# One load for the tokens of both sequences, the vector columns loaded from ScalarE's queue, and identity matmuls regrouped ahead of the first projections

## The chip, the cores and the metric

The kernel runs on the 8 NeuronCores of one Trainium2 chip. Each core computes two of the sixteen sequences on its own and no core waits for another. The metric is the device time of one execution in microseconds, taken on the slowest core. Of each core the profile gives the span, from the first to the last instruction.

## The reference

Sixteen sequences of 112 tokens of 256 numbers go through two transformer blocks. The first block is layer norm, self-attention with 16 heads of 64, layer norm, attention to a context of 375 rows of 192 numbers, layer norm, and a gated feed-forward, each with its residual. The second block is attention to the same context with 16 heads of 16, then an output projection, layer norm, a feed-forward of 1024 with gelu, and residuals. All is 32-bit. Cut to the part around the change, the start of the first block:

```python
def _ln(x, g, b):
    m = jnp.mean(x, axis=-1, keepdims=True)
    v = jnp.var(x, axis=-1, keepdims=True)
    return (x - m) * jax.lax.rsqrt(v + EPS) * g + b
...
q = (xq @ Wq).reshape(B, N, HEADS, D_HEAD)      # xq = xc = _ln(x, g1, b1)
k = (xc @ Wk).reshape(B, S, HEADS, D_HEAD)
v = (xc @ Wv).reshape(B, S, HEADS, D_HEAD)
...
x = _attn(_ln(x, g1, b1), _ln(x, g1, b1), Wq1, Wk1, Wv1, Wo1, bo1) + x
```

## The kernel before

A core holds its B = 2 sequences with N = 112 tokens in the partitions (`x_tokens`, 112 x 2 x 256). Every engine has a program of its own, written out in order by hand, and semaphores are all that ties them together. Nothing schedules: the order of the source is the order on each engine. The stages are self-attention (a), context attention (b), gated feed-forward (c), the second attention (d) and the last feed-forward (e).

Products in full precision are made of three: each weight matrix is split into a rounded part (`_hi`, made by ScalarE, `weight_hi`) and a rest (`_lo`, made by VectorE or GpSimd, `weight_lo`), and so are the normed activations (`xT_hi` by ScalarE, `xT_lo` by VectorE). `split3` multiplies hi by hi, hi by lo and lo by hi.

The start of the program, which the change touches, goes so:
- SyncE (`sync_program`) issues the loads in one row: tokens of sequence 0 (`x0`), of sequence 1 (`x1`), the first quarter of Wq (`wq1a`), the vector columns (`consts`: gains, shifts and biases, 128 x 46, so 184 bytes for each partition), the first quarter of Wk, and the other weights.
- VectorE waits for `x0`, takes its statistics (L257, L260, L262), then waits for `x1` and takes those, and only then applies the norm to sequence 0 and to sequence 1 (L269). GpSimd makes the reciprocal root between them (L276).
- TensorE runs identity matmuls into a bank that nobody reads (`keep_clock`, L1298), turns sequence 0 (L290), runs more of them, turns sequence 1, and runs a third batch. Then it begins the projections of queries and keys (L222, L223, L227). An identity matmul in 32 bits is two matmul instructions in the trace, so that the three calls of 7, 2 and 8 stand there as 14, 4 and 16.
- ScalarE loads its table, then makes `xT_hi` of sequence 0 from the bank with gain and shift (L326, which needs `consts`), then the rounded part of `wq1a` (L395), then `xT_hi` of sequence 1. VectorE makes the unrounded `xT` beside it (L346) with the same columns. GpSimd makes the rest of `wq1a` (L416) from the rounded part. The first projection waits for that rest, for both sequences' `xT_hi` and `xT`, and, since TensorE runs its own row in order, for the third batch of identity matmuls.

The host lays `x` out sequence by sequence before, so one partition's tokens of the two sequences lie apart in memory.

Of the kernel before, what the change touches and what calls it, by code (L numbers as in the profile page):

```python
# [21 lines left out]
B = BATCHES // CORES  # L22
# [23 lines left out]
for _name, _tiles in VECTORS:  # L46
# [15 lines left out]

PIECES = {"q": [128, 4, KT, 256], "k": [128, 4, KT, 256], "v": [128, 2, KT, 512]}

LOADS = ["consts", "x0", "x1", *(f"w{n}1{c}" for c in "abcd" for n in "qk"), "wv1a", "wv1b", "ctx", "rows", "wk2", "wo1", "wv2", "wq2", "wo2",
         "bv", "wk3", "wv3", "wp", "wf", "w1", "w2", "wq3", "wo3"]


# [8 lines left out]
def semaphores(nc, ctx, k):  # L77
# [40 lines left out]
        "e_gate_mm e_gelu e_hh e_hl e_out_mm e_y_mm")  # L118
    k.loaded = {w: ctx.enter_context(nc.semaphore(f"{w}_in")) for w in LOADS}

# [126 lines left out]
def norm_stats(nc, dve, k, r, b, n=1):  # L247

    at, src = 3 * (B * CHAIN[r] + b), k.y if r == 4 else k.x
    for i in range(n):  # L250
        if r == 0:
            dve.wait_ge(k.loaded[f"x{b + i}"], 16)
        elif r == 4:
            dve.wait_ge(k.y_rows, b + i + 1)
        else:
            dve.wait_ge(k.x_done, B * (r - 1) + b + i + 1)
        nc.vector.bn_stats(k.ln_st[:, b + i, :], src[:, b + i, :]).then_inc(k.ln_step, 1)  # L257
    for i in range(n):
        dve.wait_ge(k.ln_step, at + i + 1)
        nc.vector.bn_aggr(k.ln_mv[:, b + i, :], k.ln_st[:, b + i, :]).then_inc(k.ln_step, 1)  # L260
    dve.wait_ge(k.ln_step, at + 2 * n)
    nc.vector.tensor_scalar(k.ln_ve[:, b:b + n], k.ln_mv[:, b:b + n, 1], EPS, None, ALU.add).then_inc(k.ln_step, n)  # L262
# [16 lines left out]
def norm_turn(nc, pe, k, r, b):  # L279

    if r == 3:
        pe.wait_ge(k.x_done, 2 * B + b + 1)
        pe.wait_ge(k.d_v_out, NS + 2)
    else:
        pe.wait_ge(k.ln_normed, B * CHAIN[r] + b + 1)
        if r in (2, 4) and b:
            pe.wait_ge(k.ln_lo, B * r + b)
    src = k.x if r == 3 else k.xn
    for t in range(KT):
        ins = nc.tensor.transpose(norm_bank(k, r, b, t)[:, b * N:(b + 1) * N], src[:, b, t * 128:(t + 1) * 128], k.ident[0:N, 0:N])  # L290
    ins.then_inc(k.ln_turned, 1)
# [129 lines left out]
def sync_program(nc, sp, k, a, out):  # L421
    def load(name, dst, src):
        sp.dma_start(dst, src).then_inc(k.loaded[name], 16)

    for b in range(B):
        load(f"x{b}", k.x[:, b, :], a["x"][b])
    for i in range(4):
        load(f"wq1{'abcd'[i]}", k.raw1[0][:, i, :, :], a["wq1"][i])
        if i == 0:
            load("consts", k.consts[:, :], a["vectors"])  # L430
        load(f"wk1{'abcd'[i]}", k.raw1[1][:, i, :, :], a["wk1"][i])
    for i in range(2):
        load(f"wv1{'ab'[i]}", k.raw1[2][:, i, :, :], a["wv1"][i])
    load("ctx", k.ctx_raw[:, :, :, :], a["ctx"])
    load("wk2", k.raw2[1][:, :, :], a["wk2"])
    load("wv2", k.raw2[2][:, :, :], a["wv2"])
    load("rows", k.rows[:, :, :], a["rows"])
    load("wo1", k.wo1[:, :, :], a["wo1"])
    load("wq2", k.raw2[0][:, :, :], a["wq2"])
    load("wo2", k.wo2_raw[:, :, :], a["wo2"])  # L440
    load("bv", k.bv[:, :, :], a["bv"])
    sp.wait_ge(k.a_k_mm, U)
    load("wp", k.wp_raw[:, :, :], a["wp"])
    sp.wait_ge(k.a_v_mm, 2 * B)
    load("wf", k.wf_raw[:, :, :], a["wf"])
    sp.wait_ge(k.a_y_mm, B)
    load("wk3", k.wk3_raw[:, :, :], a["wk3"])
    load("wv3", k.wv3_raw[:, :, :], a["wv3"])
    sp.wait_ge(k.b_q_mm, U)
    load("w1", k.w1_raw[:, :, :], a["w1"])  # L450
    sp.wait_ge(k.b_v_mm, 2 * NS * B)
    load("wq3", k.wq3_raw[:, :, :], a["wq3"])
    load("wo3", k.wo3[:, :, :], a["wo3"])
    sp.wait_ge(k.b_k_mm, U * B)
    load("w2", k.w2_raw[:, :, :], a["w2"])
    for b in range(B):
        d_sync_stack(sp, k, b)
    for b in range(B):
        sp.wait_ge(k.x_done, 3 * B + b + 1)
        sp.dma_start(out[:, b, :], k.x[:, b, :]).then_inc(k.out_done, 16)  # L460
    sp.wait_ge(k.out_done, 16 * B)
# [602 lines left out]
def d_sync_stack(sp, k, b):  # L1064

    sp.wait_ge(k.d_kh_done, 2 * (b + 1))
    sp.wait_ge(k.d_kl_done, 2 * (b + 1))
    if b == 0:
        sp.wait_ge(k.x_done, 2 * B)
    else:  # L1070
        sp.wait_ge(k.c_value_mm, HT)
        sp.wait_ge(k.c_gate_mm, HT)
    for g in range(8):
        for r, part in enumerate((k.d_kh, k.d_kl)):
            at = 32 * (g // 2) + 16 * r
            sp.dma_start(f32(k.d_kk[b][at:at + 16, g % 2, :, :]), f32(part[16 * g:16 * g + 16, 2 * b:2 * b + 2, :])).then_inc(k.d_kk_in[b], 16)
# [218 lines left out]
def keep_clock(nc, k, bank, n):  # L1295

    for _ in range(n):
        nc.tensor.matmul(k.bank[bank][:, 0:128], k.ident[:, :], k.ident[:, :], start=True, stop=True)  # L1298


def act_table(nc, act, k, f):

    act.wait_ge(k.half_set, 1)
    nc.scalar.activation(k.warm[:, 0:1], k.half[0:1, 0:1], f)


def tensor_program(nc, pe, k):
    pe.wait_ge(k.ident_set, 2)
    keep_clock(nc, k, 7, 7)
    norm_turn(nc, pe, k, 0, 0)  # L1310
    keep_clock(nc, k, 7, 2)
    norm_turn(nc, pe, k, 0, 1)
    keep_clock(nc, k, 7, 8)

    for u in range(5):
        a_tensor_projections(nc, pe, k, u)
# [123 lines left out]
            e_tensor_out(nc, pe, k, e - 2)  # L1440


def scalar_program(nc, act, k):
    act_table(nc, act, k, ACT.Exp)
    norm_scalar(nc, act, k, 0, 0)
    weight_hi(nc, act, k, "wq1a")
# [127 lines left out]
def vector_program(nc, dve, k):  # L1574
    for b in range(B):
        norm_stats(nc, dve, k, 0, b)
# [135 lines left out]
def program(nc, a, out):  # L1712
    with ExitStack() as ctx:
        k = Core()
        place(nc, k)
        k.psum = ctx.enter_context(nc.psum_tensor("banks", [128, 8, 512], F32))
        k.bank = [k.psum[:, i, :] for i in range(8)]
        semaphores(nc, ctx, k)

        block = ctx.enter_context(nc.Block(no_gpsimd_drain=True))  # L1720

        @block.sync
        def _(sp):
            sync_program(nc, sp, k, a, out)

        @block.gpsimd
        def _(pool):
            pool_program(nc, pool, k)

        @block.scalar  # L1730
        def _(act):
            scalar_program(nc, act, k)

        @block.vector
        def _(dve):
            vector_program(nc, dve, k)

        @block.tensor
        def _(pe):
            tensor_program(nc, pe, k)  # L1740
# [4 lines left out]
def context_rows(w):  # L1745

    return np.stack([w[0:128], np.concatenate([w[128:C], w[128:C]])], axis=1)
# [37 lines left out]
def core_layout(x, context):  # L1785

    turned = np.zeros((128, B, 2, SP), np.float32)
    for b in range(B):
        turned[:, b, :, 0:S] = context_rows(context[b].T)
    return {"x": x, "ctx": turned}  # L1790


# [17 lines left out]
```

## Time and profile before

| | |
|---|---|
| median of 3 runs | 215.42 us (215.37 to 216.87) |
| the profiled execution | 215.86 us |
| its span on core 3, the slowest | 213.8 us |
| what lies around the span | 2.06 us |
| spans of the cores | 211.4 to 213.8 us |
| TensorE busy in the span | 201.4 us (94%) |

The profiled execution's time is the span of its slowest core and 2.06 us around it. In the rows below, a time at the start of a row is counted from the beginning of the span. The start of an instruction that waited for a load is the time at which that load was in.

### The profile page before, as it was taken

To read this page: it belongs to the slowest core of one execution; us is meant where nothing else is said; L and a number is where in the kernel's file an instruction comes from. 1 tells how busy PE (TensorE), PEld (TensorE's weight loads), DVE (VectorE), ACT (ScalarE), POOL (GpSimd) and SP (SyncE) were. 2 spreads that over 40 slices of the span, in tenths; PEclk is the share of its full clock that TensorE was granted. 3 is DMA by queue.
4 is the path that set the end of the run, shared out by engine and by line. 5 is a ranking of instruction groups with operands and counts; after the bars stand their busy time and mean duration, and the time that the engine had idled before them with its cause. 6 is when DMAs were issued, how large, how long until landed. Compare 5 with 4: busy or idle time off the path is not lost.

```text
span 213.8 us, 4700 instructions; the slowest of 8 cores (211.4 to 213.8 us)
## 1 busy us (share of the span) xinstructions
PE 201.4 (94%) x1746; PEld 168.2 (79%) x1746; DVE 139.3 (65%) x302; ACT 144.6 (68%) x403; POOL 76.6 (36%) x65
## 2 busy tenths in 40 slices
PE   6899998998999999999999999799999999989994
PEld 5899876876887878778787789699978666668993
DVE  1866568650558998975886776743358888596532
ACT  2646989927366988986885577444638989577661
POOL 2302649645740456644620152500049900011300
PEclk9999999999999999999999999999999999999998
DMA  4999999960300004000000730330122000000001
GB/s 76 301 313 324 289 345 325 300 221 0 98 3 0 0 0 167 34 3 0 0 3 2 273 124 5 80 65 0 35 62 51 3 0 3 2 5 0 3 0 43
DMA packets 5426, 19.01 MB, mean 89 GB/s; under 512 B 1134, under 2 KB 1708, under 8 KB 4252
## 3 DMA queue, kind: packets, MB, share of 16 engines
q1 hardware_dynamic: 5404, 18.72, 28.8%
q8 instruction: 14, 0.23, 0.5%
q14 instruction: 8, 0.07, 0.1%
HBM read 16.93 MB, written 0.23 MB: 80 GB/s over the span
## 4 chain that ended last, share of the span: by engine, by line
PE 75%; DVE 8%; ACT 7%; issue 6%; DMA 2%; POOL 1%; SPq 0%; DVEq 0%; POOLq 0%; ACTq 0%
PE banks L236 15%; PE banks L222 9%; PE banks L227 8%; PE banks L223 8%; PE banks L802 5%; PE banks L788 5%; PE banks L1139 4%; PE banks L774 4%; PE banks L1298 3%; PE banks L623 3%; PE banks L1124 2%; ACT a_probs L660 2%; DMA x_tokens<-in_x 2%; PE banks L1157 2%; DVE d_probsT L1261 2%
## 5 line engine op out<-in xcount | busy, mean ns | idle before, releaser
L866 ACT ACTIVATE b_probs<-banks,b_neg_max 112x375 f32<-112x375 f32 x32 | 18.1, 572 | 2.8 <-DVE b_neg_max L854 2.6
L276 POOL TENSOR_TENSOR ln_rstd<-ln_var_eps,minus_half 112x1 f32<-112x1 f32 (+1 forms) x7 | 4.3, 613 | 42.8 <-DVE ln_var_eps L262 42.8
L236 PE MATMUL banks<-ctxT,wk_hi 128*128 128x378 f32 x60 | 18.7, 366 | 0.3 <-ACT b_probs L866 0.3
L1242 ACT ACTIVATE d_probs<-banks,d_neg_max 112x375 f32<-112x375 f32 x32 | 18.1, 576 | 1.1 <-DVE d_neg_max L1230 1.1
L877 DVE TENSOR_SCALAR b_probs<-b_probs,b_rsums 112x375 f32<-112x375 f32 x32 | 17.2, 578 | 0.6
L236 PE MATMUL banks<-wv_hi,ctxT 128*126 128x512 f32 (+1 forms) x54 | 16.4, 364 | 0.0
L1298 PE MATMUL banks<-ident 128*128 128x128 f32 x80 | 14.5, 341 | 1.6 <-POOL ident L470 1.6
L1230 DVE TENSOR_REDUCE d_neg_max<-banks 112x2 f32<-112x750 f32 x16 | 14.9, 937 | 0.5 <-PE banks L1124 0.2
L854 DVE TENSOR_REDUCE b_neg_max<-banks 112x2 f32<-112x750 f32 x16 | 14.9, 932 | 0.3 <-PE banks L774 0.3
L1298 PEld LDWEIGHTS banks<-ident 128*128 128x128 f32 x80 | 13.2, 250 | 2.1 <-POOL ident L470 1.6
L826 ACT ACTIVATE b_k_hi<-banks 128x378 fp32r<-128x378 f32 x16 | 8.0, 500 | 9.9 <-PE banks L236 9.7
L831 DVE TENSOR_TENSOR b_k_lo<-banks,b_k_hi 128x378 fp32r<-128x378 f32 x16 | 8.8, 549 | 7.5 <-ACT b_k_hi L826 7.4
L1139 PE MATMUL banks<-ident,d_probs 112*126 112x112 f32 x96 | 12.2, 263 | 1.4 <-DVE d_probsT L1261 1.3
L236 PE MATMUL banks<-ctxT,wk_lo 128*128 128x378 f32 x40 | 13.4, 336 | 0.0
L1139 PEld LDWEIGHTS banks<-ident,d_probs 112*126 112x126 f32 x96 | 9.5, 140 | 4.9 <-issue 4.7
L802 PE MATMUL banks<-b_probsT,b_v 126*64 126x112 f32 x192 | 12.7, 267 | 0.1
L236 PEld LDWEIGHTS banks<-ctxT,wk_hi 128*128 128x128 f32 x60 | 9.9, 188 | 3.7 <-issue 2.6
L788 PE MATMUL banks<-ident,b_probs 112*126 112x112 f32 x96 | 12.6, 267 | 0.0
L236 PE MATMUL banks<-wv_lo,ctxT 128*126 128x512 f32 (+1 forms) x36 | 12.5, 356 | 0.0
L802 PEld LDWEIGHTS banks<-b_probsT,b_v 126*64 126x64 f32 x192 | 9.4, 136 | 3.4 <-issue 2.2
L416 POOL TENSOR_TENSOR wp_lo<-wp_raw,wp_hi 128x1024 fp32r<-128x1024 f32 x4 | 9.6, 2392 | 6.7 <-ACT wp_hi L395 6.7
L660 ACT ACTIVATE a_probs<-banks,a_neg_max 112x112 f32<-112x112 f32 x32 | 11.3, 432 | 1.0 <-DVE a_neg_max L650 1.0
(174 smaller groups left out, 632.1 us busy)
## 6 DMA issues: line engine op xcount, KB each, us to landing
wp_raw<-in_wp SPq DMA_DIRECT2D x1, 2048.0 KB, 20.9
w_raw<-in_w SPq DMA_DIRECT2D x2, 1024.0 KB, 7.5
wk_raw<-in_wk SPq DMA_DIRECT2D x5, 256.0 KB, 6.7
wq_raw<-in_wq SPq DMA_DIRECT2D x4, 256.0 KB, 6.3
wv_raw<-in_wv SPq DMA_DIRECT2D x2, 512.0 KB, 9.2
wk_raw<-in_wk SPq DMA_DIRECT2D x1, 1024.0 KB, 14.9
wv_raw<-in_wv SPq DMA_DIRECT2D x1, 1024.0 KB, 18.2
wo<-in_wo SPq DMA_DIRECT2D x1, 1024.0 KB, 21.8
```

The costliest lines, as they stand in the source:

```text
L222: nc.tensor.matmul(out, wh(t), xh(t), start=start and t == 0, stop=False)
L223: nc.tensor.matmul(out, wl(t), xh(t), start=False, stop=False)
L227: ins = nc.tensor.matmul(out, wh(t), xl(t), start=False, stop=stop and t == kt - 1)
L236: ins = nc.tensor.matmul(out, c if turned else w, w if turned else c, start=(i == 0), stop=(i == len(passes) - 1))
L660: ins = nc.scalar.activation(k.a_P[:, p, j, u, :], k.bank[2 * p + j][0:N, u * N:(u + 1) * N], ACT.Exp, bias=k.a_nm[:, p, j, u:u + 1], accu ...
L788: ins = nc.tensor.transpose(k.bank[4 + j][0:ST, s * N:(s + 1) * N], k.b_P[:, 2 * (w % B_BUFS) + j, ST * s:ST * (s + 1)], k.ident[0:N, 0:N])
L802: ins = nc.tensor.matmul(k.bank[6][64 * j:64 * j + 64, 0:N], k.b_v[:, s, h * DH:(h + 1) * DH], k.b_PT[:, w % 2, j, s * N:(s + 1) * N], sta ...
L866: nc.scalar.activation(k.b_P[:, 2 * (w % B_BUFS) + j, 0:S], k.bank[2 * p + j][0:N, 0:S], ACT.Exp, bias=k.b_nm[:, p, j:j + 1], accum_out=k. ...
L877: ins = nc.vector.tensor_scalar(at, at, k.b_rc[:, p, j:j + 1], None, ALU.mult)
L1139: ins = nc.tensor.transpose(k.bank[4 + j][0:ST, s * N:(s + 1) * N], k.d_P[:, i % 2, 2 * half + j, ST * s:ST * (s + 1)], k.ident[0:N, 0:N])
L1242: nc.scalar.activation(k.d_P[:, i % 2, 2 * half + j, 0:S], k.bank[2 * half + j][0:N, 0:S], ACT.Exp, bias=k.d_nm[:, half, j:j + 1], accum_o ...
L1298: nc.tensor.matmul(k.bank[bank][:, 0:128], k.ident[:, :], k.ident[:, :], start=True, stop=True)
```

## The change

The tokens of both sequences come in one load, for which the host lays them out token by token, so that a partition's 2 x 256 numbers lie together. The two waits on `x0` and `x1` become waits on the one load. The vector columns are no longer issued by SyncE behind `wq1a` but by ScalarE as its first instruction, ahead of its table load. The three batches of identity matmuls become 6, 2 and 9 calls, which are 12, 4 and 18 matmul instructions.

```diff
-LOADS = ["consts", "x0", "x1", *(f"w{n}1{c}" for c in "abcd" for n in "qk"), ...
+LOADS = ["consts", "x", *(f"w{n}1{c}" for c in "abcd" for n in "qk"), ...
...
         if r == 0:
-            dve.wait_ge(k.loaded[f"x{b + i}"], 16)
+            dve.wait_ge(k.loaded["x"], 16)
...
-    for b in range(B):
-        load(f"x{b}", k.x[:, b, :], a["x"][b])
+    load("x", k.x[:, :, :], a["x"])
     for i in range(4):
         load(f"wq1{'abcd'[i]}", k.raw1[0][:, i, :, :], a["wq1"][i])
-        if i == 0:
-            load("consts", k.consts[:, :], a["vectors"])
         load(f"wk1{'abcd'[i]}", k.raw1[1][:, i, :, :], a["wk1"][i])
...
 def tensor_program(nc, pe, k):
     pe.wait_ge(k.ident_set, 2)
-    keep_clock(nc, k, 7, 7)
+    keep_clock(nc, k, 7, 6)
     norm_turn(nc, pe, k, 0, 0)
     keep_clock(nc, k, 7, 2)
     norm_turn(nc, pe, k, 0, 1)
-    keep_clock(nc, k, 7, 8)
+    keep_clock(nc, k, 7, 9)
...
-def scalar_program(nc, act, k):
+def scalar_program(nc, act, k, a):
+    act.dma_start(k.consts[:, :], a["vectors"]).then_inc(k.loaded["consts"], 16)
     act_table(nc, act, k, ACT.Exp)
...
-    return {"x": x, "ctx": turned}
+    return {"x": x.transpose(1, 0, 2), "ctx": turned}
```

On SyncE, at the head of its program, the difference is this (`x_tokens` are the tokens, `vector_columns` the columns; a minus is the row before, a plus the row now):

```order
-L1722 UNCONDITIONAL_BRANCH
-L423 DMA x_tokens<-in_x 112x256 x2
+L1720 UNCONDITIONAL_BRANCH
+L423 DMA x_tokens<-in_x 112x512
 L423 DMA wq_raw<-in_wq 128x512
-L423 DMA vector_columns<-in_vectors 128x46
 L423 DMA wk_raw<-in_wk 128x512
```

Behind one token load now stand Wq's and Wk's first quarters, each with fewer loads ahead of it: one fewer for `wq1a`, two fewer for all that follows.

On TensorE, at the head of its program, this stood before (`ident` is the identity, `ln_out` the normed tokens; a 32-bit matmul is one row's count here and two in the trace):

```order
L1298 MATMUL banks<-ident 128x128 x7
L290 MATMUL banks<-ident,ln_out 128x112 x2
L1298 MATMUL banks<-ident 128x128 x2
L290 MATMUL banks<-ident,ln_out 128x112 x2
L1298 MATMUL banks<-ident 128x128 x8
L222 MATMUL banks<-xT_hi,wq_hi 128x224
```

And this stands there now:

```order
L1295 MATMUL banks<-ident 128x128 x6
L290 MATMUL banks<-ident,ln_out 128x112 x2
L1295 MATMUL banks<-ident 128x128 x2
L290 MATMUL banks<-ident,ln_out 128x112 x2
L1295 MATMUL banks<-ident 128x128 x9
L222 MATMUL banks<-xT_hi,wq_hi 128x224
```

One identity matmul has gone from ahead of the first turn to behind the second, and the count of all is as before.

## Rows read from the trace of the kernel before

**Rows 1.** The page: busy time, share of the span, instructions.

```profile
PE 201.4 (94%) x1746; PEld 168.2 (79%) x1746; DVE 139.3 (65%) x302; ACT 144.6 (68%) x403; POOL 76.6 (36%) x65
```

**Rows 2.** Spans of four of the cores, with mean granted clock.

```profile
core 0: 211.4 us, clock 1.000
...
core 3: 213.8 us, clock 0.997
...
core 6: 213.0 us, clock 1.000
core 7: 212.5 us, clock 1.000
```

**Rows 3.** Timeline of core 3: start, us, engine, line, instruction, [idle before, releaser].

```profile
0.75 0.86 SPq L423 DMA_DIRECT2D x_tokens<-in_x  x2
1.57 3.36 PE L1298 MATMUL banks<-ident 128*128 128x128 f32 x14 [1.57 <-POOL ident L470]
2.12 0.43 SPq L423 DMA_DIRECT2D vector_columns<-in_vectors  x1
3.44 0.43 DVE L257 BATCH_NORM_STATS2 ln_stats<-x_tokens 112x6 f32<-112x256 f32 x1 [3.44 <-DMA x_tokens<-in_x]
5.11 0.43 DVE L257 BATCH_NORM_STATS2 ln_stats<-x_tokens 112x6 f32<-112x256 f32 x1 [0.83 <-DMA x_tokens<-in_x]
6.32 0.63 PE L290 MATMUL banks<-ident,ln_out 112*128 112x112 f32 x2 [1.39 <-DVE ln_out L269]
7.13 0.89 ACT L326 ACTIVATE xT_hi<-banks,vector_columns 128x112 fp32r<-128x112 f32 x2 [4.90 <-DMA vector_columns<-in_vectors]
7.92 0.62 ACT L395 ACTIVATE wq_hi<-wq_raw 128x512 fp32r<-128x512 f32 x1
7.99 3.46 PE L1298 MATMUL banks<-ident 128*128 128x128 f32 x16
8.68 1.27 POOL L416 TENSOR_TENSOR wq_lo<-wq_raw,wq_hi 128x512 fp32r<-128x512 f32 x1 [2.01 <-ACT wq_hi L395]
11.21 0.35 PE L222 MATMUL banks<-xT_hi,wq_hi 128*128 128x224 f32 x1
```

**Rows 4.** Timeline of core 7, the same stretch.

```profile
2.82 0.43 DVE L257 BATCH_NORM_STATS2 ln_stats<-x_tokens 112x6 f32<-112x256 f32 x1 [2.82 <-DMA x_tokens<-in_x]
3.57 0.42 DVE L257 BATCH_NORM_STATS2 ln_stats<-x_tokens 112x6 f32<-112x256 f32 x1
4.87 0.64 PE L290 MATMUL banks<-ident,ln_out 112*128 112x112 f32 x2
6.00 1.96 PE L1298 MATMUL banks<-ident 128*128 128x128 f32 x16
8.74 1.26 POOL L416 TENSOR_TENSOR wq_lo<-wq_raw,wq_hi 128x512 fp32r<-128x512 f32 x1 [3.71 <-ACT wq_hi L395]
10.15 0.34 PE L222 MATMUL banks<-xT_hi,wq_hi 128*128 128x224 f32 x1 [2.19 <-POOL wq_lo L416]
```

**Rows 5.** Timeline of core 0, the same stretch.

```profile
3.03 0.43 DVE L257 BATCH_NORM_STATS2 ln_stats<-x_tokens 112x6 f32<-112x256 f32 x1 [3.03 <-DMA x_tokens<-in_x]
5.08 0.64 PE L290 MATMUL banks<-ident,ln_out 112*128 112x112 f32 x2 [0.15 <-DVE ln_out L269]
6.60 1.96 PE L1298 MATMUL banks<-ident 128*128 128x128 f32 x16
8.96 0.34 PE L222 MATMUL banks<-xT_hi,wq_hi 128*128 128x224 f32 x1 [0.40 <-POOL wq_lo L416]
```

**Rows 6.** Timeline of core 6: third identity batch, first projection.

```profile
7.91 2.82 PE L1298 MATMUL banks<-ident 128*128 128x128 f32 x16
10.49 0.35 PE L222 MATMUL banks<-xT_hi,wq_hi 128*128 128x224 f32 x1
```

**Rows 7.** Landing after issue on core 3, by tile: vector_columns, then wq_raw.

```profile
DMA to landing us min/median/max: 4.9/4.9/4.9
...
DMA to landing us min/median/max: 5.1/6.3/7.8
```

More of the change, by code:

```diff
@@ L63 @@
 PIECES = {"q": [128, 4, KT, 256], "k": [128, 4, KT, 256], "v": [128, 2, KT, 512]}
-LOADS = ["consts", "x0", "x1", *(f"w{n}1{c}" for c in "abcd" for n in "qk"), "wv1a", "wv1b", "ctx", "rows", "wk2", "wo1", "wv2", "wq2", "wo2",
+LOADS = ["consts", "x", *(f"w{n}1{c}" for c in "abcd" for n in "qk"), "wv1a", "wv1b", "ctx", "rows", "wk2", "wo1", "wv2", "wq2", "wo2",
          "bv", "wk3", "wv3", "wp", "wf", "w1", "w2", "wq3", "wo3"]
@@ L1731, in _ @@
         def _(act):
-            scalar_program(nc, act, k)
+            scalar_program(nc, act, k, a)
         @block.vector
```

## The prediction

> **What bounds the kernel now.** I read the page first. It shows TensorE busy for 94% of the span [rows 1], so what is left to gain is where TensorE stands still or does what nobody reads. Only the first 11 us are touched by the change. So the next view is the list of the cores' spans [rows 2], and beside it the start of the first projection in each core's timeline (L222) [rows 3 to 6]. It starts at 8.96 us on core 0, 10.15 on core 7, 10.49 on core 6 and 11.21 on core 3. The spans less these starts are 202.44, 202.35, 202.51 and 202.59 us. The starts lie 2.25 us apart, the rest of the program 0.24 us. Everything behind the first projection thus takes 202.5 us, whenever it begins, and no weight load is late for a start as early as 8.96. The kernel's time is therefore a sum of three: the first projection's start on the slowest core, 202.5 us, and the 2.06 us around the span. For the profiled execution it is 11.21 + 202.59 + 2.06 = 215.86. By the same sum the median of the runs, 215.42, is a slowest start of about 10.86, which 0.35 us of chance in the start explains.
>
> What ends last before that start differs from core to core. On core 3 it is TensorE's own third batch of identity matmuls: 16 of them from 7.99 on take 3.46 us and the first projection follows at once, while its last input, the rest of `wq1a`, was made by 8.68 + 1.27 = 9.95 [rows 3]. On cores 0 and 7 it is that rest (L416) after a wait of TensorE of 0.40 and 2.19 us [rows 4, 5]. The same 16 matmuls took 1.96 us there. So TensorE has two paces, and the reader should compare the four batches: 1.96 us on cores 0 and 7, 2.82 on core 6 (a change of pace inside the batch), 3.46 on core 3 [rows 3 to 6]. These are the levels of 2.4 and 1.2 GHz. The mean granted clock, 0.997 to 1.000 [rows 2], does not show it, so I go by the durations. What went ahead differs too: core 7 turned sequence 0 at 4.87, before its first batch had run out; core 0 waited 0.15 us; core 3 waited 1.39 us, with the first batch over at 1.57 + 3.36 = 4.93 [rows 3 to 5]. The cores that kept TensorE busy had the fast pace by the third batch.
>
> **One load for the tokens.** Before, sequence 0 is in at 2.82, 3.03 and 3.44 us; sequence 1 on core 3 only at 5.11, on core 7 by 3.57 [rows 3 to 5]. VectorE runs in order, so a late sequence 1 holds up the norm of sequence 0. That is why core 3 turns sequence 0 at 6.32, 2.88 us after its tokens were in, where cores 0 and 7 needed 2.05. With one load, in at a time X, the path from X to the first turn is those 2.05 us, and to the third batch 3.18 us (core 7, 6.00 less 2.82) to 3.57 us (core 0, 6.60 less 3.03). The trace has no load of 224 KB from the first place of the queue. X cannot well be under 2.82 to 3.44, since half of its bytes took that long. The upper bound is core 3's 5.11, when the second half was in. The load goes out whole at 0.75, where the second was issued some 0.4 us later (two in 0.86 us). I take 3.2 to 3.8 us, with 3.5 in the middle, since it is nearest to sequence 1 on core 7 (3.57 at the latest), and 3.7 for the slowest of eight.
>
> **The columns from ScalarE.** Before, they were issued at 2.12 and landed 4.9 us later, at 7.0, so that ScalarE began `xT_hi` at 7.13 on core 3, though the turn was made at 6.95 [rows 3, 7]. On a core with early tokens this is the stall: core 7 turned at 4.87 and still made the rest of `wq1a` only at 8.74 [rows 4]. Issued at about 0.75 and with the same 4.9 us the columns are in at 5.65; at the pace of a token load, by 3.5. Both are ahead of the turn's end at X + 2.05 + 0.63 = 6.2, so the wait is gone either way. The instruction costs ScalarE about 0.43 us [rows 3], hidden, as its next work waits for X. Its 23 KB may sit among the tokens' packets and cost X up to 0.3 us, which is within the range of X. The Trainium skill (DMA: Bandwidth & Descriptors, Issuing engines are not separate DMA queues) says that loads issued by different engines run on the same 16 DMA engines and interleave, so that issuing elsewhere saves only the issue time. By that rule the columns would land at the later of my two times; by both the sum is the same.
>
> What is late next is the path over ScalarE and GpSimd. `xT_hi` starts 0.81 us after the first turn starts (core 3, an upper bound, since it waited for the columns), `wq_hi` 0.79 us after that, `wq_lo` 0.76 us after that and runs 1.27, and the projection starts 0.15 us behind it (core 7: 8.74 + 1.26 to 10.15). From X that is 2.05 + 0.81 + 0.79 + 0.76 + 1.27 + 0.15 = 5.83 us: 9.3 us for X = 3.5 and 9.5 for X = 3.7.
>
> **The identity matmuls.** The first batch of 12 instead of 14 takes 3.36 x 12/14 = 2.9 us and ends at 4.45. With X = 3.5 the first turn starts at 5.55, so that TensorE stands still for 1.1 us, close to core 3's 1.39 and far from core 0's 0.15. Two instructions less there cost nothing by themselves, but widen the pause by 0.48 us. Two more in the third batch cost 2 x 1.96/16 = 0.25 us at the fast pace and 2 x 3.46/16 = 0.43 us at the slow one, on the path wherever the batch ends last. The batch of 18 takes 2.2 us fast, 3.17 at core 6's mix, and 3.9 slow. The projection starts 0.24 us before the modelled end of the batch (7.99 + 3.46 = 11.45 against 11.21 on core 3; 10.73 against 10.49 on core 6). For X = 3.7 the start by TensorE is 3.7 + 3.57 - 0.24 = 7.03 and the batch: 9.2 fast, 10.2 mixed, 10.9 slow. With a pause like core 3's on every core, more cores than before will be slow or mixed, and of eight the slowest counts. I take 10.5, between mixed and slow: one of the four cores in the rows was slow, one mixed, and the slow end needs a whole batch without a rise.
>
> The Trainium skill (TensorE: Matmul & The Clock Gate, Part 1: The HAM clock gate) says that the array's clock has an idle level of 1.2 and a busy level of 2.4 GHz and that the moment of the rise varies from run to run. The four batches above agree with that. By the rule alone nobody could say which core will be slow, and the term would stay between 9.2 and 10.9.
>
> **The sum.** 10.5 + 202.5 + 2.06 = 215.1 us, against 215.86 for the profiled execution (0.7 us less) and 215.42 for the median (0.3 us less, 0.15%). Nearly all that the loads save, from 11.2 down to 9.5 by the path over GpSimd, is taken by a third batch that is longer and mostly slow.
>
> **The rivals.** Within 1% is about what a measurement of this kernel can tell from no change; 1% is 2.15 us.
>
> *The fast pace everywhere.* The pause ahead of the first turn is short (X near 3.0, as on cores 0 and 7) or does not matter. Then the path over GpSimd ends last: X + 5.83 with X = 3.5 to 3.7 is 9.3 to 9.5, time 213.9 to 214.1. For it: cores 0 and 7. Against it: the batch takes out two matmuls just ahead of the pause, and a bigger load is not likely to land earlier than half of it.
>
> *The tokens all land late.* This is the slower one. Whatever delayed sequence 1 to 5.11 on core 3 now delays both, since the one load is whole only with its last piece. Then the first turn is at 5.11 + 2.05 = 7.16 instead of 6.32, and the third batch starts at 5.11 + 3.57 = 8.7 instead of 7.99: the start is 5.11 + 5.83 = 10.9 at the fast pace (the path over GpSimd then ends last) and 5.11 + 3.33 + 3.9 = 12.3 at the slow one, the time 215.5 to 216.9, the middle 216.2. It decides from X = 10.86 - 3.33 - 3.9 = 3.6 on if the pace is slow, and from X = 10.86 - 5.83 = 5.0 on if it is fast. For it: on core 3 this delay is in the trace. Against it: core 7 has both halves by 3.57 and core 3 had the first half by 3.44.
>
> *The change does not reach the bound.* `wq1a` itself is late: its landing took 5.1 to 7.8 us after issue [rows 7]. Issued at 1.2 it would be in at 6.3 to 9.0. ScalarE needs it at X + 3.65 = 7.2, so the early end changes nothing, while the late end gives a start of 9.0 + 0.76 + 1.27 + 0.15 = 11.2 and 215.7 us. Against it: on core 3 ScalarE took `wq1a` up straight behind `xT_hi`, at 7.92, without a wait [rows 3].
>
> **How the numbers follow.** Chances: the forecast's case (mixed or slow third batch with early tokens, 214.6 to 215.5) 0.50; fast pace everywhere 0.20; late tokens 0.20; late `wq1a` 0.10. The range should leave out 0.2: the low end is the fast case's 213.9; the high end takes most of the late case, 216.4. Faster by over 1% needs under 213.27, a start of 8.7, which is below every start in the rows and needs X under 2.9 and the fast pace: 0.04. Slower by over 1% needs 217.57, a start of 13.0, which is late tokens beyond 5.11 with the slow pace, 5.8 + 7.2: 0.05. The rest, 0.91, is within 1%.
>
> **What would show it.** In the profile after: the first statistics at 3.2 to 3.8 on all cores and the second right behind them; `xT_hi` right behind the turn with no wait for the columns; a pause of about 1 us ahead of the first turn; third batches of 2.2 to 3.9 us, and on the slowest core no wait between the batch and L222; spans less starts of 202.5 again. The prediction is wrong if that last difference moves by over 0.3 us (then a weight load or another engine has become late), if the first statistics come at 5 us, or if the batch of 18 is at 2.2 us on every core.

## The result

| | before | changed |
|---|---|---|
| median of 20 runs | 215.39 us | 216.55 us |
| the profiled execution | 215.86 us | 216.48 us |
| its span, slowest core | 213.8 us (core 3) | 214.4 us (core 6) |
| first projection starts on that core | 11.21 us | 11.90 us |
| tokens in, over the eight cores | sequence 0 2.8 to 3.5 us, sequence 1 up to 5.56 us | both 3.6 to 5.4 us |

The changed kernel is slower: the ratio to the kernel before is 1.0046, with a 95% interval of 1.0030 to 1.0061. The ratio leaves out the few executions of either kernel in which a group of cores showed a lower granted clock, so it is not quite that of the two medians. Forecast were 215.1 us, 0.15% faster, in a range of 213.9 to 216.4. The measured median lies above the range, and the change goes the other way.

The spans of the changed kernel's cores, which answer to [rows 2]:

```profile
core 2: 211.8 us, clock 1.000
...
core 6: 214.4 us, clock 1.000
...
core 7: 213.5 us, clock 1.000
```

The start of the slowest core, core 6, in its timeline, which answers to [rows 3]:

```profile
0.74 0.41 ACTq L1441 DMA_DIRECT2D vector_columns<-in_vectors  x1
...
0.75 0.39 SPq L423 DMA_DIRECT2D x_tokens<-in_x  x1
...
5.43 0.43 DVE L257 BATCH_NORM_STATS2 ln_stats<-x_tokens 112x6 f32<-112x256 f32 x1 [5.43 <-DMA x_tokens<-in_x]
...
7.48 0.63 PE L290 MATMUL banks<-ident,ln_out 112*128 112x112 f32 x2 [2.98 <-DVE ln_out L269]
...
8.15 0.87 ACT L326 ACTIVATE xT_hi<-banks,vector_columns 128x112 fp32r<-128x112 f32 x2 [5.47 <-PE banks L290]
...
9.16 2.98 PE L1295 MATMUL banks<-ident 128*128 128x128 f32 x18
...
9.69 1.28 POOL L416 TENSOR_TENSOR wq_lo<-wq_raw,wq_hi 128x512 fp32r<-128x512 f32 x1 [2.05 <-ACT wq_hi L395]
...
11.90 0.35 PE L222 MATMUL banks<-xT_hi,wq_hi 128*128 128x224 f32 x1
```

The reader follows the first column. Both loads go out at 0.75. The tokens are in at 5.43, which is 4.7 us after issue, and everything hangs on them: first turn 2.05 us later, after a pause of TensorE of 2.98 us; third batch 3.73 us after the tokens, for 2.98 us; the rest of `wq1a` at 9.69 + 1.28 = 10.97, nearly a microsecond before it is needed; the projection at 11.90. `xT_hi` starts on the turn (its releaser is TensorE's L290), so the wait for the columns that stood in [rows 3] is gone.

The other end is core 2, whose pace was fast, the one to lay beside [rows 4, 5]:

```profile
3.74 0.43 DVE L257 BATCH_NORM_STATS2 ln_stats<-x_tokens 112x6 f32<-112x256 f32 x1 [3.74 <-DMA x_tokens<-in_x]
...
6.70 2.19 PE L1295 MATMUL banks<-ident 128*128 128x128 f32 x18
...
9.25 0.34 PE L222 MATMUL banks<-xT_hi,wq_hi 128*128 128x224 f32 x1 [0.36 <-POOL wq_lo L416]
```

And core 7 had the tokens first of all, 0.1 us before core 2, and still starts 1.6 us later, since its third batch took 3.71 us:

```profile
3.64 0.43 DVE L257 BATCH_NORM_STATS2 ln_stats<-x_tokens 112x6 f32<-112x256 f32 x1 [3.64 <-DMA x_tokens<-in_x]
...
7.37 3.71 PE L1295 MATMUL banks<-ident 128*128 128x128 f32 x18
...
10.83 0.35 PE L222 MATMUL banks<-xT_hi,wq_hi 128*128 128x224 f32 x1
```

The spans less the starts are 202.55 (core 2), 202.50 (core 6) and 202.67 us (core 7). Nothing behind the first projection has changed. The profiled time is 11.90 + 202.50 + 2.08 = 216.48.

### The profile page after: what moved, and what is told of

Same layout as the page of the kernel before. It is cut to its first block, busy times and chain, and to the rows that moved or that the text cites. A ratio compares the mean times of both kernels' runs of the same rounds, so it can differ in the third digit from the quotient of the medians.

```text
span 214.4 us, 4699 instructions; the slowest of 8 cores (211.8 to 214.4 us)
## 1 busy us (share of the span) xinstructions
PE 200.5 (94%) x1746; PEld 167.3 (78%) x1746; DVE 139.3 (65%) x302; ACT 144.6 (67%) x403; POOL 76.5 (36%) x65
## 4 chain that ended last, share of the span: by engine, by line
PE 74%; DVE 9%; ACT 7%; issue 6%; DMA 2%; POOL 1%; DVEq 0%; POOLq 0%; ACTq 0%
PE banks L236 15%; PE banks L222 9%; PE banks L227 8%; PE banks L223 8%; PE banks L799 5%; PE banks L785 5%; PE banks L1136 4%; PE banks L771 4%; PE banks L620 3%; PE banks L1295 3%; DMA x_tokens<-in_x 2%; DVE d_probsT L1258 2%; ACT a_probs L657 2%; PE banks L1121 2%; PE banks L1154 2%
## 5 line engine op out<-in xcount | busy, mean ns | idle before, releaser
L1295 PE MATMUL banks<-ident 128*128 128x128 f32 x80 | 13.6, 325 | 1.6 <-POOL ident L467 1.6
L1295 PEld LDWEIGHTS banks<-ident 128*128 128x128 f32 x80 | 12.3, 234 | 2.1 <-POOL ident L467 1.6
```

## The experiments

Fourteen kernels were run beside the kernel before. Kernels 2, 3, 5, 8 and 10 start from the kernel before, the others from the changed one. Three numbers such as 20, 4, 8 are the identity matmul instructions of the three batches; the kernel before has 14, 4, 16 and the changed one 12, 4, 18. The table has the landing of the first tokens and the start of the first projection over the eight cores of the one profile of each, and the times. The kernels 1 to 4, 5 to 8, 9 and 10, 11 and 12, and 13 and 14 each ran together with the kernel before on one chip; across these groups only the ratios can be compared, and where two intervals overlap the order of the two kernels is not shown.

| kernel | tokens in, us | first projection, us | median, us | ratio to before, 95% interval |
|---|---|---|---|---|
| changed | 3.64 to 5.43 | 9.25 to 11.90 | 216.55 | 1.0046 [1.0030, 1.0061] |
| 1 identities undone | 3.79 to 5.01 | 9.30 to 12.04 | 215.72 | 1.0028 [1.0005, 1.0052] |
| 2 columns only | 3.00 to 3.52 | 8.55 to 10.54 | 215.27 | 0.9999 [0.9982, 1.0016] |
| 3 one load only | 3.51 to 4.02 | 9.29 to 10.78 | 215.62 | 1.0003 [0.9984, 1.0023] |
| 4 changed, 20, 4, 8 | 3.72 to 4.52 | 9.57 to 10.03 | 214.87 | 0.9980 [0.9963, 0.9997] |
| 5 identities only | 2.79 to 3.34 | 9.08 to 11.83 | 216.19 | 1.0020 [1.0000, 1.0040] |
| 6 changed, 20, 4, 18 | 3.59 to 5.01 | 9.22 to 10.53 | 214.80 | 0.9964 [0.9940, 0.9988] |
| 7 changed, 12, 4, 8 | 3.72 to 4.81 | 9.28 to 10.35 | 215.86 | 1.0019 [0.9991, 1.0047] |
| 8 two loads, 18, 4, 8 | 3.10 to 3.66 | 9.05 to 9.96 | 214.42 | 0.9941 [0.9914, 0.9969] |
| 9 columns behind the table load, 20, 4, 8 | 3.82 to 4.96 | 9.32 to 10.47 | 215.10 | 0.9969 [0.9949, 0.9990] |
| 10 tokens on both queues, 18, 4, 8 | 3.53 to 4.16 | 9.03 to 9.77 | 214.41 | 0.9947 [0.9923, 0.9970] |
| 11 weights held, 20, 4, 8 | 3.51 to 3.71 | 9.27 to 9.57 | 214.11 | 0.9942 [0.9919, 0.9964] |
| 12 columns second, 20, 4, 8 | 3.40 to 4.45 | 9.03 to 9.96 | 214.41 | 0.9976 [0.9948, 1.0003] |
| 13 changed, weights held | 3.51 to 3.74 | 9.64 to 10.76 | 215.54 | 0.9992 [0.9975, 1.0008] |
| 14 weights held, 18, 4, 8 | 3.42 to 3.82 | 9.05 to 9.82 | 214.16 | 0.9914 [0.9883, 0.9944] |

### 1: the identity matmuls undone

```diff
-    keep_clock(nc, k, 7, 6)
+    keep_clock(nc, k, 7, 7)
...
-    keep_clock(nc, k, 7, 9)
+    keep_clock(nc, k, 7, 8)
```

> The changed kernel with the identity matmuls back at 14, 4 and 16 instructions. Theory A (one load for the tokens lands later on the slowest core, 5.4 us in the profile of the changed kernel): the tokens stay late, and the shorter third batch gives back 0.25 to 0.43 us, so 0.8 to 1.0 us over the kernel before shrinks to 0.4 to 0.8 us. Theory B (the regrouped identity matmuls are the loss, by the longer pause and the longer third batch): the whole loss is gone, 215.2 to 215.5 us.

The time is 0.46 us over the kernel before, inside theory A's 0.4 to 0.8. A loss stays (1.0028, interval from 1.0005), so theory B alone does not hold. That a part of it went, from 1.0046, is likely but not shown, as the two intervals overlap. In its timeline on core 7, the slowest, the tokens are again in only at 5.01 and the third batch of 16 takes 3.65 us:

```profile
5.01 0.43 DVE L257 BATCH_NORM_STATS2 ln_stats<-x_tokens 112x6 f32<-112x256 f32 x1 [5.01 <-DMA x_tokens<-in_x]
...
8.74 3.65 PE L1295 MATMUL banks<-ident 128*128 128x128 f32 x16
...
12.04 0.53 PE L222 MATMUL banks<-xT_hi,wq_hi 128*128 128x224 f32 x1
```

### 2: only the columns from ScalarE

```diff
-        if i == 0:
-            load("consts", k.consts[:, :], a["vectors"])
...
+    act.dma_start(k.consts[:, :], a["vectors"]).then_inc(k.loaded["consts"], 16)
     act_table(nc, act, k, ACT.Exp)
```

> The kernel before with only the vector columns moved to ScalarE's queue. Theory C (the columns' 128 short pieces mix with the tokens' and delay them): first statistics at 3.6 us or later instead of 2.8 to 3.5, and 0.3 to 1 us slower. Theory A: the tokens land as before (2.8 to 3.5 and 3.6 to 5.6 us), cores that waited for the columns start 0.5 to 1.5 us earlier, and the slowest core, which waits for its third batch, gains little: 0 to 0.3 us faster.

Theory C falls for tokens in two loads: they land as before, 3.00 to 3.52 us for sequence 0. As theory A has it, cores that had waited for the columns start earlier, down to 8.55, and the time stays, since the slowest core still waits for a slow third batch. Core 7:

```profile
7.24 3.59 PE L1296 MATMUL banks<-ident 128*128 128x128 f32 x16
...
10.54 0.40 PE L222 MATMUL banks<-xT_hi,wq_hi 128*128 128x224 f32 x1
```

### 3: only the tokens in one load

```diff
-    for b in range(B):
-        load(f"x{b}", k.x[:, b, :], a["x"][b])
+    load("x", k.x[:, :, :], a["x"])
```

> The kernel before with only the tokens in one load, the columns still from SyncE behind the first quarter of Wq. Theory A: first statistics at 3.6 to 4.4 us on most cores and 5 or more on some, third batches starting at 7.0 to 7.8, 0.3 to 0.9 us slower. Theory C: first statistics at 3.2 to 3.6 us on all cores, and 0 to 0.5 us faster.

Between the two theories. The tokens are later than sequence 0 alone (mean 3.82 against 3.16) but none came at 5, and the time is that of before. So one load by itself does no harm here that these runs can tell, and no good either. The slowest core once more has the slow pace:

```profile
7.47 3.65 PE L1297 MATMUL banks<-ident 128*128 128x128 f32 x16
...
10.78 0.46 PE L222 MATMUL banks<-xT_hi,wq_hi 128*128 128x224 f32 x1
```

### 4: the pause filled and the third batch cut

```diff
-    keep_clock(nc, k, 7, 6)
+    keep_clock(nc, k, 7, 10)
...
-    keep_clock(nc, k, 7, 9)
+    keep_clock(nc, k, 7, 4)
```

> The changed kernel with 20, 4 and 8 identity matmul instructions: the pause ahead of the first turn is filled and the third batch is cut. If the slow pace and the long third batch stand on the path (as the forecast said), the third batch costs 0.9 to 1.7 us and ends before the rest of the first quarter of Wq is made, so each core starts at its token landing + 5.8 us: 9.5 to 10.2 on most cores, 11.2 where the tokens land at 5.4; 214.3 to 215.8 us, 0.7 to 1.5 us faster than the changed kernel. If the batch only hides what is late anyway, it is within 0.2 us of the changed kernel.

Faster than the kernel before by 0.2%, and than the changed one by 0.7%. All eight cores now have a third batch of 1.07 us and start within 0.5 us of each other. On the slowest, core 7, the batch is over at 8.54 and `wq_lo` at 9.88, and the projection follows that:

```profile
4.52 0.43 DVE L257 BATCH_NORM_STATS2 ln_stats<-x_tokens 112x6 f32<-112x256 f32 x1 [4.52 <-DMA x_tokens<-in_x]
...
7.47 1.07 PE L1295 MATMUL banks<-ident 128*128 128x128 f32 x8
...
8.62 1.26 POOL L416 TENSOR_TENSOR wq_lo<-wq_raw,wq_hi 128x512 fp32r<-128x512 f32 x1 [1.90 <-ACT wq_hi L395]
...
10.03 0.34 PE L222 MATMUL banks<-xT_hi,wq_hi 128*128 128x224 f32 x1 [1.48 <-POOL wq_lo L416]
```

### 5: only the identity matmuls regrouped

```diff
-    keep_clock(nc, k, 7, 7)
+    keep_clock(nc, k, 7, 6)
...
-    keep_clock(nc, k, 7, 8)
+    keep_clock(nc, k, 7, 9)
```

> The kernel before with only the identity matmuls regrouped to 12, 4 and 18. Theory B (longer pause ahead of the first turn, so that fewer cores have the fast pace in the third batch, and that batch is longer): 0.3 to 0.5 us slower than before, as the changed kernel stands to the one with 14, 4 and 16. If the regrouping costs only together with late tokens: within 0.1 us of before.

A ratio of 1.0020, 0.4 us, close to what kernel 1 gave back; the interval reaches from no loss to 0.9 us. The slowest core has the pause (1.93 us) and then 18 matmuls at the slow pace, 4.07 us:

```profile
6.42 0.63 PE L290 MATMUL banks<-ident,ln_out 112*128 112x112 f32 x2 [1.93 <-DVE ln_out L269]
...
8.10 4.07 PE L1298 MATMUL banks<-ident 128*128 128x128 f32 x18
...
11.83 0.53 PE L222 MATMUL banks<-xT_hi,wq_hi 128*128 128x224 f32 x1
```

### 6: the pause filled, the third batch left long

```diff
-    keep_clock(nc, k, 7, 6)
+    keep_clock(nc, k, 7, 10)
```

> The changed kernel with 20, 4 and 18 identity matmul instructions: the pause is filled, the third batch stays long. If the pause is what keeps the pace slow, the third batch takes about 2.2 us on all cores and ends before the rest of the first quarter of Wq: start at the token landing + 5.8 us, 214.7 to 215.0 us, as with 20, 4 and 8. If the length of the third batch was the loss, 216.0 to 216.4 us, as the changed kernel.

Filling alone is enough: 0.9964, the third batch of 18 takes 2.19 us on all eight cores, though pauses of up to 0.85 us are left. On core 6 the tokens came at 5.01, late as in the changed kernel, and it nevertheless starts at 10.53, not near 12:

```profile
5.01 0.43 DVE L257 BATCH_NORM_STATS2 ln_stats<-x_tokens 112x6 f32<-112x256 f32 x1 [5.01 <-DMA x_tokens<-in_x]
...
7.97 2.19 PE L1295 MATMUL banks<-ident 128*128 128x128 f32 x18
...
10.53 0.34 PE L222 MATMUL banks<-xT_hi,wq_hi 128*128 128x224 f32 x1 [0.37 <-POOL wq_lo L416]
```

### 7: the third batch cut, the pause left

```diff
-    keep_clock(nc, k, 7, 9)
+    keep_clock(nc, k, 7, 4)
```

> The changed kernel with 12, 4 and 8 identity matmul instructions: the pause stays, the third batch is cut. The batch takes 0.9 to 1.7 us and no longer ends last, so the first projection starts at the token landing + 5.8 us, 9.5 to 10.2 on most cores. If only the batch's length counts: 214.7 to 215.2 us. If the slow pace then falls on the first projections, the span less the start grows from 202.5 to 202.8 to 203.5 on the cores that are still slow: 215.3 to 216.0 us.

The second alternative. The starts are about as early as in kernel 4, 9.28 to 10.35, but on three cores the slow pace falls on the projections. The slowest core is core 1: 214.9 - 10.32 = 204.58 us behind the start instead of 202.5. It shows the clock itself. First its span and timeline:

```profile
core 1: 214.9 us, clock 0.984
```

```profile
6.86 0.41 PE L290 MATMUL banks<-ident,ln_out 112*128 112x112 f32 x2 [2.36 <-DVE ln_out L269]
...
7.11 0.62 PE L1295 MATMUL banks<-ident 128*128 128x128 f32 x4
...
7.76 1.80 PE L1295 MATMUL banks<-ident 128*128 128x128 f32 x8
...
10.32 0.53 PE L222 MATMUL banks<-xT_hi,wq_hi 128*128 128x224 f32 x1 [0.75 <-POOL wq_lo L416]
```

Then its stretches (from and to, their length, then PE, PEld, DVE, ACT and POOL busy with their counts; granted clock; DMA share; GB/s):

```profile
7.00:8.00 1.00, 1.00 (x10) 1.00 (x10) 0.93 (x3) 0.65 (x2) 0.01 (x1) 0.95 1.10 274
...
8.00:9.00 1.00, 1.00 (x7) 1.00 (x6) 0.83 (x3) 1.00 (x3) 0.10 (x1) 0.50 0.98 281
...
13.00:14.00 1.00, 1.00 (x7) 1.00 (x6) 0.00 (x0) 0.00 (x0) 0.00 (x0) 0.50 0.93 340
...
15.00:16.00 1.00, 1.00 (x11) 1.00 (x11) 0.91 (x2) 0.41 (x2) 0.00 (x0) 1.00 0.93 305
```

TensorE stood still for 2.36 us, had the fast pace for the turns and four identity matmuls (0.62 us), and fell within the batch of 8 (1.80 us where kernel 4 has 1.07). The granted clock is 0.50 from there to 14 us, the level of 1.2 GHz, and back at 1.00, that of 2.4 GHz, in the stretch from 15 us, after work without a longer pause from 10.32 on. TensorE made 7 matmuls a microsecond at the lower level and 11 at the higher.

The Trainium skill (TensorE: Matmul & The Clock Gate, Part 1: The HAM clock gate) names these two levels and puts an idle engine at the lower one. The granted clock of 0.50 and 1.00 agrees with the levels. In these rows the fall comes about 1 us behind the pause and not in it.

### 8: two loads of tokens, columns from ScalarE, 18, 4 and 8

```diff
 # kernel 2, and
-    keep_clock(nc, k, 7, 7)
+    keep_clock(nc, k, 7, 9)
...
-    keep_clock(nc, k, 7, 8)
+    keep_clock(nc, k, 7, 4)
```

> The kernel before with the columns from ScalarE's queue and 18, 4 and 8 identity matmul instructions; the tokens stay in two loads. If one load costs time by its later landing (3.6 to 5.4 us against 3.0 to 3.5), each core starts at its first turn (5.4 to 5.9) + 3.5 us: 9.0 to 9.6 us, 213.6 to 214.4 us, 0.4 to 0.8 us faster than one load with 20, 4 and 8. If the one load is no later in effect, since the second sequence's load holds VectorE up as long: within 0.2 us of that kernel, 214.7 to 215.0 us.

0.9941 against 0.9964 of kernel 6 on the same chip; the intervals overlap, and the batches differ too, so that two loads are better than one is not shown. The starts are 0.4 us earlier in the mean (9.38 against 9.81). Two cores started later than the expected 9.6. Core 0 did, at 9.83, since sequence 1 was in only at 4.96. Core 3 did, at 9.96, by something new: ScalarE stood 1.14 us for `wq1a` itself.

```profile
7.78 0.63 ACT L395 ACTIVATE wq_hi<-wq_raw 128x512 fp32r<-128x512 f32 x1 [1.14 <-DMA wq_raw<-in_wq]
...
9.96 0.34 PE L222 MATMUL banks<-xT_hi,wq_hi 128*128 128x224 f32 x1 [2.67 <-POOL wq_lo L416]
```

### 9: the columns issued later

```diff
-    act.dma_start(k.consts[:, :], a["vectors"]).then_inc(k.loaded["consts"], 16)
     act_table(nc, act, k, ACT.Exp)
+    act.dma_start(k.consts[:, :], a["vectors"]).then_inc(k.loaded["consts"], 16)
```

> The kernel with one token load, 20, 4 and 8 identity matmul instructions and the columns from ScalarE, but now issued behind its table load, at about 2.2 us instead of 0.75. If it is the columns' pieces beside the tokens' that delay the one load (3.6 to 5.4 us, mean 4.2, in five kernels that issue both at once, against 3.5 to 4.0, mean 3.8, with the columns from SyncE), the tokens land at 3.5 to 4.0 again and the start comes at 9.3 to 9.8 us: 213.9 to 214.5 us. If the delay is from the weights' loads moving up in SyncE's row, the landings stay at a mean of 4.2 and the time at 214.8.

This is kernel 4 with the two lines exchanged. The landings stay where they were, 3.82 to 4.96, mean 4.22. But the exchange did not do what it was to do. The columns were to go out at about 2.2 us, and on all eight cores they went out at 0.88, beside the table load and not behind it, only 0.14 us later than in kernel 4:

```profile
0.75 1.28 ACT L1301 ACT_TABLE_LOAD   x1 [0.75 <-PEq L1802]
...
0.88 0.38 ACTq L1442 DMA_DIRECT2D vector_columns<-in_vectors  x1
```

So this kernel says nothing on whether the columns' pieces delay the tokens. Kernels 11, 13 and 14 say more: there the columns go out at 0.74 with no weight under way, and the tokens are in by 3.82 on every core. The columns alone do not make the late landings.

On core 5, the slowest, the row of TensorE is worth a look:

```profile
1.57 4.09 PE L1295 MATMUL banks<-ident 128*128 128x128 f32 x20 [1.57 <-POOL ident L467]
...
7.01 0.41 PE L290 MATMUL banks<-ident,ln_out 112*128 112x112 f32 x2 [1.35 <-DVE ln_out L269]
...
7.92 1.07 PE L1295 MATMUL banks<-ident 128*128 128x128 f32 x8
```

The pause of 1.35 us was not filled here, longer than any of the 1.06 to 1.29 us of kernel 13 below, where seven of eight third batches ran slow or mixed, and still all is at the fast pace. Twenty matmuls at the slow pace take 4.64 us (core 0); these took 4.09, so the rise had come within them, ahead of the pause.

### 10: sequence 1 from ScalarE

```diff
 # kernel 8, and
-    for b in range(B):
-        load(f"x{b}", k.x[:, b, :], a["x"][b])
+    load("x0", k.x[:, 0, :], a["x"][0])
...
+    act.dma_start(k.x[:, 1, :], a["x"][1]).then_inc(k.loaded["x1"], 16)
     act.dma_start(k.consts[:, :], a["vectors"]).then_inc(k.loaded["consts"], 16)
```

> Two token loads, sequence 0 from SyncE and sequence 1 from ScalarE ahead of the columns, 18, 4 and 8 identity matmul instructions. If the second load's place in SyncE's row makes it late (3.9 to 5.6 us), both sequences are in by 3.8 us on all cores and the late starts (9.8 to 10.0) of the kernel with both loads on SyncE go: 213.6 to 214.2 us. If the two queues only share the same transfer engines, both land at 3.5 to 4.2 and the time stays at 214.4 us.

The second alternative: landings of 3.53 to 4.16 and 214.41 us. Sequence 0, which landed at 3.0 to 3.7 from the head of its queue, is now slower too: 3.23 us in the mean of kernel 8 against 3.92 here. Sequence 1 from the other queue is one cause that this can have, and the weights another, as they too stand one issue nearer to sequence 0 (`wq1a` at 1.2 us instead of 1.65); the run does not tell them apart. The Trainium skill (DMA: Bandwidth & Descriptors, Issuing engines are not separate DMA queues) says that loads of different queues run on the same engines and interleave. The later landing here agrees with it.

### 11: the weights held until the tokens are in

```diff
     load("x", k.x[:, :, :], a["x"])
+    sp.wait_ge(k.loaded["x"], 16)
```

on top of kernel 4.

> The kernel with one token load, columns from ScalarE and 20, 4 and 8 identity matmul instructions, with SyncE waiting for the tokens before it issues any weight. If the weights' transfers, issued 0.45 us behind the tokens', share the engines with them and delay them: the tokens land at 2.9 to 3.4 us on all cores instead of 3.7 to 4.5, while the first quarter of Wq comes late, at 6.5 to 8, so that the start moves to 9 to 10.5. If one load of 224 KB simply takes this long: 3.7 us or more, as before, and everything behind it is later by 2.5 us.

The landings draw together: 3.51 to 3.71 on all cores, against 3.72 to 4.52 in kernel 4, and four of its five executions were at 214.10 to 214.13 us. The first expectation was half right. The scatter goes with the weights, but 224 KB alone do not land at 2.9 to 3.4; 3.5 to 3.7 is what this load takes. The first quarter of Wq, issued at 3.7 instead of 1.2, was in time: the projection starts 5.9 us after the tokens on core 6. Here the first turn waits for the 20 identity matmuls (6.00), where the tokens would allow 3.71 + 2.05 = 5.76:

```profile
3.71 0.43 DVE L257 BATCH_NORM_STATS2 ln_stats<-x_tokens 112x6 f32<-112x256 f32 x1 [3.71 <-DMA x_tokens<-in_x]
...
6.00 0.58 PE L290 MATMUL banks<-ident,ln_out 112*128 112x112 f32 x2
...
9.57 0.34 PE L222 MATMUL banks<-xT_hi,wq_hi 128*128 128x224 f32 x1 [1.21 <-POOL wq_lo L416]
```

### 12: the columns second in SyncE's row

```diff
     load("x", k.x[:, :, :], a["x"])
+    load("consts", k.consts[:, :], a["vectors"])
...
-    act.dma_start(k.consts[:, :], a["vectors"]).then_inc(k.loaded["consts"], 16)
```

on top of kernel 4.

> The same kernel with the columns from SyncE again, second in its row, between the tokens and the first quarter of Wq. With the weights' loads 0.45 us further behind the tokens, their pressure on the tokens' load falls: landings at a mean of 3.8 instead of 4.2, as with the columns third in the row, starts at 9.3 to 9.9 and 214.3 to 214.7 us. If the spacing does not matter, the landings stay at 4.2 and the time at 214.9.

Inconclusive. The mean landing is 3.84, as in the first expectation, but one core has 4.45, and the ratio, 0.9976 with an interval up to 1.0003, is no different from kernel 4's.

### 13: the change as it is, with the weights held

```diff
     load("x", k.x[:, :, :], a["x"])
+    sp.wait_ge(k.loaded["x"], 16)
```

> The changed kernel as it is, 12, 4 and 18 identity matmul instructions, with only the wait of SyncE for the tokens ahead of the first weight. If the late and scattered landing (3.6 to 5.4 us) makes the part of the loss that is over the slow pace, the tokens land at 3.5 to 3.7 on all cores, the third batch stays slow on most, and the slowest start is 3.6 + 3.3 + 3.9 = 10.8: 215.3 to 215.6 us, the time before, against 216.0 to 216.5 as changed. If landing does not matter to the slowest core, 216.0 or more.

0.9992: this one wait takes the changed kernel from 216.5 back to the time of before, by 0.54% of ratio, and here the intervals lie apart. The tokens land at 3.51 to 3.74, seven of eight third batches are slow or mixed (3.06 to 3.73 us), and the slowest start is the expected 10.8:

```profile
3.62 0.43 DVE L257 BATCH_NORM_STATS2 ln_stats<-x_tokens 112x6 f32<-112x256 f32 x1 [3.62 <-DMA x_tokens<-in_x]
...
7.35 3.66 PE L1296 MATMUL banks<-ident 128*128 128x128 f32 x18
...
10.76 0.35 PE L222 MATMUL banks<-xT_hi,wq_hi 128*128 128x224 f32 x1
```

### 14: the weights held, 18, 4 and 8

```diff
 # kernel 11, and
-    keep_clock(nc, k, 7, 10)
+    keep_clock(nc, k, 7, 9)
```

> One token load, weights held until the tokens are in, columns from ScalarE, 18, 4 and 8 identity matmul instructions instead of 20, 4 and 8. With 20 the first turn started at 5.9 to 6.0, behind the batch, while the tokens allowed 5.6 to 5.75. With 18 the turn waits for the tokens: start 0.2 to 0.3 us earlier, 9.3 on the slowest core, 213.8 to 214.0 us. If the pause that opens lets the pace fall, the third batch or the first projections are slow and it is 214.1 us or more.

The lowest ratio of all, 0.9914, but its interval, up to 0.9944, overlaps those of kernels 8, 10 and 11, and its 214.16 us are no less than kernel 11's 214.11. The shorter first batch is thus not shown to gain anything. The time is 0.16 us more than expected, and not by the pace, which held: every third batch took 1.07 us. Seven cores start by 9.4. Core 3 starts at 9.82, because `wq1a` landed late: ScalarE waited 0.41 us for it and took it up at 7.63. The held weights are only just in time.

```profile
7.63 0.63 ACT L395 ACTIVATE wq_hi<-wq_raw 128x512 fp32r<-128x512 f32 x1 [0.41 <-DMA wq_raw<-in_wq]
...
9.82 0.34 PE L222 MATMUL banks<-xT_hi,wq_hi 128*128 128x224 f32 x1 [1.56 <-POOL wq_lo L416]
```

## Why the prediction was wrong

**The frame held.** The sum of the slowest start, 202.5 and 2.06 gives the profiled time of the changed kernel to two hundredths: 11.90 + 202.5 + 2.06 = 216.46 against 216.48. Over all cores of all kernels the part behind the start was 202.3 to 202.9 us, but for three cores of kernel 7, whose projections ran at the slow pace (203.55 to 204.58).

**The step that failed is the landing of the one load.** The prediction took "3.2 to 3.8 us, with 3.5 in the middle" and 3.7 for the slowest of eight. Measured were 3.64 to 5.43, and over the six kernels that issue the weights directly behind the one load, with no columns between (changed, 1, 4, 6, 7, 9), 48 landings with a mean of 4.2, of which eight were at 4.67 or later. Five of the six profiled executions had at least one of these. Put into the prediction's own sum, 5.43 gives 5.43 + 3.57 - 0.24 = 8.76 for the start without the batch, and with the 2.98 us of that batch 11.74, within 0.16 of the 11.90 measured. With the assumed 3.7 and the same batch it would have been 10.0. Kernel 13, with all tokens in by 3.74, shows what the late landings cost in time: 0.54%, 1.2 us. So the mechanism was a rival's, "the tokens all land late", which was given 0.20 and 215.5 to 216.9 us.

**What was left out of that step** is that taking two loads out of SyncE's row also moves the weights up towards the tokens, by one issue (0.45 us) for `wq1a` and two for `wk1a`. The prediction gave it no price. Kernel 13 shows that the weights' loads are needed for the loss: with them held back and nothing else changed, the landings shrink to 3.51 to 3.74 and the whole loss is gone. The columns alone are not the cause, as they went out at 0.74 there too. Open is what turns weights close behind the tokens from harmless to late. `wq1a` stood at 1.20 us in kernel 3 as well, and with the columns third in SyncE's row the tokens came at 3.82 in the mean; with the columns second (kernel 12) at 3.84. None of these sixteen landings was at 4.67 or later. Both kernels differ from the changed one in two things, `wk1a` one issue later (in kernel 12 `wq1a` too) and no columns from ScalarE beside the tokens. Kernel 9 was to tell these apart and did not, since its columns went out at 0.88.

**The identity matmuls were priced nearly rightly.** The batch of 18 was put at 2.2 fast, 3.17 mixed, 3.9 slow; the changed kernel has 2.19 to 3.71, on six of eight cores over 2.9. The slow end was too low: kernel 5 has 4.07 us, and the first batch of [rows 3], 14 in 3.36 us, gives 4.3 for 18. The 3.46 us that stood for it was itself a batch whose end was fast. The regrouping alone was to cost 0.25 to 0.43 us; kernel 5 has 0.2%, 0.4 us, with an interval of 0 to 0.9. That more identity matmuls ahead of the first turn would help was not said: kernel 6 has 20 there and gains 0.8% over the changed kernel.

**The pause alone does not decide the pace.** The prediction read from four cores that a pause like core 3's leads to the slow pace. Core 1 of the same trace has a longer one and a fast third batch:

```profile
6.77 0.41 PE L290 MATMUL banks<-ident,ln_out 112*128 112x112 f32 x2 [1.85 <-DVE ln_out L269]
...
7.88 1.96 PE L1298 MATMUL banks<-ident 128*128 128x128 f32 x16
```

In the changed kernel core 7 paused least, 1.18 us, and had the slowest batch, while core 5 paused 1.97 and was fast. In the eight kernels with 18 or 20 matmuls ahead of the turn, 62 of 64 third batches were at the fast pace throughout and the other two nearly (1.16 and 1.32 us for 8), also behind pauses of up to 1.35 us. So what helped there may be that TensorE worked longer ahead of the pause as much as that the pause was shorter. No kernel here separates the two.

**The columns were right.** They land 3.1 to 4.8 us after an issue at 0.74, the wait is gone, and alone they bring nothing that can be told (kernel 2, 0.9999 [0.9982, 1.0016]), since the slowest core waits for its third batch.

**The path over GpSimd was a little too long.** From the tokens to the start it is 5.83 in the prediction and 5.51 on core 7 of kernel 4, where the turn ran at the fast pace, and 5.68 on core 0 of kernel 7, where it did not.

**The late `wq1a`** of the third rival was not seen in the changed kernel: on all eight cores ScalarE took it up straight behind `xT_hi`. A wait of ScalarE for it stands only in kernels 8, 13 and 14, on one to three cores each. The 5.1 to 7.8 us of [rows 7] that the prediction gave it are those of all four quarters of Wq; its own on that core was 5.1.

**Two errors met.** The choice of 10.5 for the slowest start lay between mixed and slow with early tokens. Kernel 13 has the early tokens and gives 10.76 and 215.54 us, so even there the forecast was 0.4 us low: the batch of its slowest core, 3.66 us, is nearer to the slow end than to the mixed case, and a value between the middle and the end was too hopeful for a maximum.

## What to carry to other kernels

Where eight cores run one program and the slowest counts, cost each step at its worst of eight, not at its middle. Moving later loads up towards one that the start of the program waits for is a change with a price of its own, and holding them back until it is in is worth a run: here it took away a loss of 0.5%, though in kernels 13 and 14 the first quarter of Wq then came late on one core each. Matmuls that are there for the clock are worth trying ahead of the work that arrives late: eight more of them there (20, 4, 18 against 12, 4, 18) gained 0.8%, though the batch behind stayed as long. And read in the trace when a moved instruction really ran, before the run is taken to say anything: the columns of kernel 9 hardly moved.

## What the hardware showed that I had not expected

The clock can fall in the midst of busy work. On core 1 of kernel 7 TensorE paused for 2.36 us, came back at the fast pace for some 1 us and then ran at a granted clock of 0.50 until after 14 us, with one wait of 0.75 us in it. Core 3 of kernel 1 did the same behind a pause of 2.06 us: a second batch of 4 in 0.62 us, and then the third, of 16, in 3.52, with the granted clock at 0.50 from 8 to 11 us.

The granted clock in the profile stands at 1.00 from the start, even over batches that ran at half pace, such as the first of [rows 3], 14 matmuls in 3.36 us; where I read 0.50 in it, a fall had come after a rise, as in kernel 7. At the head of a program the durations of equal matmuls tell the level, and the clock's column does not.

A load of 224 KB that went out first, with none behind it in its queue, took 2.7 to 3.1 us to land (24 landings, 3.42 to 3.82 us in the span, kernels 11, 13 and 14), and up to 4.7 us when others followed it at 0.45 us, though it was ahead of them in its queue. The columns went out beside it from ScalarE in both cases.
